# A four-layer graph and expert kernel: second graph product by tokens, one residual add less a transpose, row signalled ahead, new order of the first stage

## The edit

Five things change, four of them in the first stage.

1. The second graph convolution is computed with tokens on the partitions. `B1`, `ctok`, `G2`, `cG2`, `M2`, `relu2` and `B2` go. `U` is h times w2_neigh, `cU` its copy, `V` puts the bias and h times w2_loop into the bank, `W` adds adj times the copy. w2 and b2 are halved once in the preparation.
2. `x1b` does relu, the residual and the add in one operation from that bank. (`x1a` stays, and waits for `apply1` alone.)
3. In a step, `turn` signals its first product (the next row) ahead of the second. A ScalarE item `take` copies the turned matrices, which VectorE did. `h1` takes one sum of squares in place of two; the off-diagonal is computed once at the end.
4. A new `ORDER_A` with seven steps for each pair, and a list `END_A` with the last eight steps, the last pair's behind items, the tables and the tridiagonal's end.
5. The gate's products and the counts move to other banks of PSUM.

```diff
-STEPS_PER_PAIR = STEPS // PAIRS
+STEPS_PER_PAIR = 7
 ORDER_A = steps("""
-h1:0 T1:0 T1:1 rA:0 sq:0 G1:0 cT1:0 h2:0 exp:0 G1:1 x1a:0 fold:0 x1a:1 stat1:0 fcopy:0 prob:0 cT1:1
...
+T1:0 sums:0 G1:0 sq:0 take:0 stat1:0 pos:0 stat1:1 h1:0 h2:0 fold:0 x1a:0 x1a:1 rA:0 aggr1:0 h1:1 cT1:0
+fcopy:0 cG1:0 take:1 sq:1 h2:1 aggr1:1 prob:0 cmp:0 h1:2 h2:2 inv1:0 h1:3 inv1:1 h2:3 x1b:0 h1:4 h2:4
+stat2:0 aggr2:0 h1:5 inv2:0 h2:5 x1b:1 stat2:1 turn:0 G1:1 M1:0 fold:1 T1:1 turn:1 U:0 V:0 exp:0 relu1:0
+fcopy:1 std1:0 sq:2 take:2 cU:0 cG1:1 fcopy:2 std1:1 cT1:1 take:3 sq:3 apply1:0 fcopy:3 relu1:1 sq:4 take:4
+cpre:0 cU:1 fcopy:4 std2:0 sq:5 take:5 apply2:0 fcopy:5 cT2:0 std2:1 take:6 sq:6 apply2:1 fcopy:6 fold:2
+turn:2 M1:1 W:0 fold:3 turn:3 pre:0 U:1 fold:4 turn:4 V:1 W:1 fold:5 T2:0 turn:5 logit:0 aggr2:1 fold:6 T2:1
+cT2:1 turn:6 h1:6 inv2:1 apply1:1 h2:6 logit:1 send:0""")
+END_A = steps("""
+sq:0 h1:0 sums:0 take:0 fold:0 pos:0 turn:0 fold:1 fcopy:0 turn:1 fold:2 h2:0 rA:0 h1:1 h2:1 h1:2 prob:0
+h2:2 cmp:0 h1:3 h2:3 sq:1 take:1 exp:0 fcopy:1 sq:2 take:2 fcopy:2 sq:3 take:3 fcopy:3 sq:4 take:4 cpre:0
+fcopy:4 sq:5 take:5 fcopy:5 take:6 sq:6 turn:2 fold:3 turn:3 pre:0 h1:4 h2:4 h1:5 h2:5 fold:4 turn:4
+counted:0 fold:5 turn:5 fold:6 turn:6 fcopy:6 sq:7 take:7 table:0 h1:6 h2:6 h1:7 h2:7 fold:7 tri:0 send:0
+turn:7 fcopy:7""")
...
 # TensorE
-                elif name == "B1":
+                elif name == "U":
                     pe.wait_ge(s["relu1"], n)
-                    transposes(T[i], work[6 + i]).then_inc(s["B1"], 1)
-                elif name == "G2":
-                    pe.wait_ge(s["ctok"], n)
                     for k in range(BLOCKS):
-                        last = mm(G[i][:, k * P:(k + 1) * P], work[8 + i][:, k * P:(k + 1) * P], adjT[:])
-                    last.then_inc(s["G2"], 1)
-                elif name == "M2":
-                    pe.wait_ge(s["cG2"], n)
-                    mm(HB[i][:], gw[:, 2, :], work[6 + i][:], stop=False)
-                    mm(HB[i][:], gw[:, 3, :], work[4 + i][:], start=False).then_inc(s["M2"], 1)
-                elif name == "B2":
-                    pe.wait_ge(s["relu2"], n)
-                    transposes(T[i], work[8 + i]).then_inc(s["B2"], 1)
+                        last = mm(G[i][:, k * P:(k + 1) * P], work[6 + i][:, k * P:(k + 1) * P], gw[:, 3, :])
+                    last.then_inc(s["U"], 1)
+                elif name == "V":
+                    pe.wait_ge(s["relu1"], n)
+                    mm(HB[i][:], onesb[0:3, :], b0b[:, EXPERTS:EXPERTS + 1, :].broadcast_to([3, BLOCKS, D]), stop=False)
+                    for k in range(BLOCKS):
+                        last = mm(HB[i][:, k * P:(k + 1) * P], work[6 + i][:, k * P:(k + 1) * P], gw[:, 2, :],
+                                  start=False, stop=False)
+                    last.then_inc(s["V"], 1)
+                elif name == "W":
+                    pe.wait_ge(s["cU"], n)
+                    mm(HB[i][:], adjT[:], work[8 + i][:], start=False).then_inc(s["W"], 1)
...
                 elif name == "fold":
                     pe.wait_ge(s["h2"], step + 1)
+                    pe.wait_ge(s["take"], step + 1)
                     mm(E[:, NODES:2 * NODES], red[:, 0:2, :], H[:, 0:NODES]).then_inc(s["fold"], 1)
                 elif name == "turn":
                     pe.wait_ge(s["fcopy"], step + 1)
-                    mm(E[:, 0:NODES], H[:, 0:1].broadcast_to([P, P]), red[:, 1, :])
-                    mm(E[:, 2 * NODES:4 * NODES], H[:], AH_Q).then_inc(s["turn"], 1)
+                    mm(E[:, 0:NODES], H[:, 0:1].broadcast_to([P, P]), red[:, 1, :]).then_inc(s["row"], 1)
+                    mm(turned, H[:], AH_Q).then_inc(s["turn"], 1)
...
 # ScalarE
                 elif name == "sq":
                     act.wait_ge(s["h1"], step + 1)
-                    nc.scalar.activation(hs_[:, 7:8], hs_[:, 2:3], ACT.Sqrt).then_inc(s["sq"], 1)
+                    nc.scalar.activation(norms_[:, step:step + 1], vrow[:, 1:2], ACT.Sqrt, scale=vrow[:, 1:2],
+                                         bias=hs_[:, 1:2]).then_inc(s["sq"], 1)
+                elif name == "take":
+                    act.wait_ge(s["turn"], step + 1)
+                    nc.scalar.activation(hs_[:, 11:12], turned[:, 0:1], ACT.Copy,
+                                         scale=const("below")[:, step:step + 1]).then_inc(s["vcol"], 1)
+                    copy(red[:, 0:3:2, :], turned.rearrange("p (a n) -> p a n", n=NODES)).then_inc(s["take"], 1)
...
 # VectorE
                 elif name == "x1b":
-                    dve.wait_ge(s["B2"], n)
+                    dve.wait_ge(s["W"], n)
                     dve.wait_ge(s["x1a"], n)
-                    V_.scalar_tensor_tensor(xs, tile3(T[i][:]), 0.5, xs, ALU.mult, ALU.add) \
-                        .then_inc(s["x1b"], 1)
+                    V_.scalar_tensor_tensor(xs, tile3(HB[i][:]), 0.0, xs, ALU.max, ALU.add).then_inc(s["x1b"], 1)
...
                 elif name == "h1":
-                    dve.wait_ge(s["turn"], step + 1)
+                    width = NODES - 1 - step
+                    alpha, mnz, sign = (t_[:, step:step + 1] for t_ in (pivots, none_left, signs))
+                    dve.wait_ge(s["row"], step + 1)
                     link(V_.tensor_tensor(vrow[:, 1:NODES], E[:, 1:NODES],
-                                          C[:, bass.ds(CONSTS["strip"][0] + step + 1, NODES - 1)], ALU.mult))
-                    V_.tensor_tensor_reduce(out=scrap[:, 0:NODES - 1], in0=vrow[:, 1:NODES],
-                                            in1=vrow[:, 1:NODES], scale=1.0, scalar=1e-30, op0=ALU.mult,
-                                            op1=ALU.add, accum_out=total).then_inc(s["h1"], 1)
-
-                    link(V_.tensor_tensor_reduce(out=scrap[:, NODES:2 * NODES - 2], in0=vrow[:, 2:NODES],
-                                                 in1=vrow[:, 2:NODES], scale=1.0, scalar=1e-30,
-                                                 op0=ALU.mult, op1=ALU.add, accum_out=sigma))
-                    V_.tensor_copy(diag[:, bass.ds(step, 1)], E[:, 0:1])
-                    take_turned()
-                    V_.tensor_tensor(vcol0, E[:, 2 * NODES:2 * NODES + 1], C[:, bass.ds(CONSTS["below"][0] + step, 1)], ALU.mult)
+                                          const("strip")[:, step + 1:step + NODES], ALU.mult))
+                    left = vrow[:, 2:max(width, 2) + 1]
+                    V_.tensor_tensor_reduce(out=scrap[:, 0:left.shape[1]], in0=left, in1=left, scale=1.0,
+                                            scalar=1e-30, op0=ALU.mult, op1=ALU.add, accum_out=sigma) \
+                        .then_inc(s["h1"], 1)
                     V_.tensor_copy(alpha, vrow[:, 1:2])
-                    V_.tensor_scalar(sign, vrow[:, 1:2], 0.0, 2.0, ALU.is_ge, ALU.mult)
-                    V_.tensor_scalar(minus_nz, sigma, 2e-30, -1.0, ALU.is_gt, ALU.mult)
-                    link(V_.tensor_scalar(nz, sigma, 2e-30, None, ALU.is_gt))
-                    V_.scalar_tensor_tensor(abs_alpha, sign, -1.0, alpha, ALU.add, ALU.mult)
-                    link(V_.scalar_tensor_tensor(snz, sign, -1.0, nz, ALU.add, ALU.mult))
+                    V_.tensor_scalar(twice_positive, vrow[:, 1:2], 0.0, 2.0, ALU.is_ge, ALU.mult)
+                    link(V_.tensor_copy(diag[:, step:step + 1], E[:, 0:1]))
+                    V_.tensor_scalar(mnz, sigma, 2e-30, -1.0, ALU.is_gt, ALU.mult)
+                    V_.tensor_scalar(sign, twice_positive, -1.0, None, ALU.add)
+                    link(V_.scalar_tensor_tensor(abs_alpha, twice_positive, -1.0, alpha, ALU.add, ALU.mult))
                 elif name == "h2":
                     dve.wait_ge(s["sq"], step + 1)
-                    V_.scalar_tensor_tensor(half_vv, nrm, abs_alpha, total, ALU.mult, ALU.add)
-                    link(V_.scalar_tensor_tensor(vrow[:, 1:2], nrm, snz, alpha, ALU.mult, ALU.add))
+                    V_.scalar_tensor_tensor(half_vv, nrm, abs_alpha, nrm, ALU.add, ALU.mult)
+                    link(V_.scalar_tensor_tensor(vrow[:, 1:2], nrm, sign, alpha, ALU.mult, ALU.add))
                     V_.reciprocal(inv, half_vv)
-                    V_.scalar_tensor_tensor(offd[:, bass.ds(step, 1)], vrow[:, 1:2], nz, alpha,
-                                            ALU.mult, ALU.subtract)
+                    dve.wait_ge(s["vcol"], step + 1)
...
```

More of the change, by code:

```diff
@@ L166, with walk_out, walk @@
 BEHIND_C = ("stat2", "aggr2", "std2", "inv2", "apply2", "xT", "cxT", "mean")
-def walk(engine, order, ahead, behind, item, begin=lambda where, it: None, rolled=True):
+def walk_out(order, ahead, behind, end, item):
+    for name, i in order:
+        if name in ahead:
+            item(name, i, 0)
+    for it in range(PAIRS):
+        for name, i in order:
+            if name in ahead:
+                if it + 1 < PAIRS:
+                    item(name, i, it + 1)
+            elif name in behind:
+                if it:
+                    item(name, i, it - 1)
+            else:
```

(73 more changed lines are left out.)

190 lines of the change are left out of this document (89 added, 101 removed).

## The computation

```python
def graph_conv(x, adj, w_loop, w_neigh, b):
    return x @ w_loop + adj @ (x @ w_neigh) + b
def L0_gnn(x):                                  # first stage
    h = relu(graph_conv(x, adj, w1_loop, w1_neigh, b1))
    h = relu(graph_conv(h, adj, w2_loop, w2_neigh, b2))
    return (x + h) * 0.5
x = x + L0_gnn(layernorm(x))
x = x + L0_ffn(layernorm(x))                    # gate, softmax, top 2 of 8 experts
x = x + L1_gnn(layernorm(x))                    # U relu(U^T x W1 + b1) W2 + b2, U = eigh(L_norm)
x = x + L1_ffn(layernorm(x))                    # experts by graph, last layer norm
```

## The kernel as it stood

| | us |
|---|---|
| median of 3 runs | 1102.08 |
| lowest, highest | 1101.41, 1113.65 |
| the profiled execution's own time | 1101.28 |
| its span in the profile | 1099.5 |

### Its profile

One profiled execution on the slowest core, in us unless ns is written; L12 is line 12 of the kernel. 1 busy time (PEld: TensorE's weight loads), 2 busy tenths in 40 slices (PEclk: granted clock), 3 DMA queues, 4 the chain that ended last, 5 costly groups with the idle time before them and its releaser, 6 DMA issues.

```text
span 1099.5 us, 16047 instructions
## 1 busy us (share of the span) xinstructions
PE 708.0 (64%) x3304; PEld 510.1 (46%) x3304; DVE 761.5 (69%) x3701; ACT 486.3 (44%) x1113; POOL 460.1 (42%) x852
## 2 busy tenths in 40 slices
PE   0468667576866762098888889215786159999931
PEld 0346545464554542065555556203453037777621
DVE  2867687776778665147777777676886766666685
ACT  0345344444534431053334335004987016767675
POOL 4003544646355466346666667500000913333234
PEclk9968596777868665588889889557998559999965
DMA  9700100001010000433232332351000000000023
GB/s 261 183 1 1 44 12 33 27 17 41 4 43 14 31 33 25 144 97 99 84 96 89 88 95 84 107 184 56 0 0 0 1 0 1 0 0 0 0 58 95
DMA packets 45621, 58.99 MB, mean 54 GB/s; under 512 B 11307, under 2 KB 28851, under 8 KB 45558
## 3 DMA queue, kind: packets, MB, share of 16 engines
q1 hardware_dynamic: 35222, 34.42, 11.0%
q0 software_dynamic: 10336, 23.89, 6.7%
HBM read 29.99 MB, written 28.29 MB: 53 GB/s over the span
## 4 chain that ended last, share of the span: by engine, by line
DVE 44%; PE 32%; ACT 7%; issue 7%; DMA 2%; POOL 2%; SPq 2%; DVEq 2%; ACTq 0%; POOLq 0%; PEldq 0%
PE bank L624 30%; DVE rec L1377 5%; DVE piv L1375 4%; DVE work L1414 2%; ACT work L1030 2%; ACT work L1103 2%; PE bank L628 2%; POOL placed L554 1%; DVE hs_ L1293 1%; DVE H L1294 1%; DVE vrow L1287 1%; PE bank L633 1%; DVE offd L1289 1%; DVE X L1423 1%; DVE stA L1564 1%
## 5 line engine op out<-in xcount | busy, mean ns | idle before, releaser
L624 PE MATMUL bank<-work,ring 128*128 128x256 f32 (+1 forms) x732 | 225.5, 457 | 11.8 <-DVE work L1714 5.3
L572 POOL DMA_INDIRECT results<-work,result_rows x156 | 150.5, 964 | 103.9 <-DVE work L1414 60.3
L624 PEld LDWEIGHTS bank<-work,ring 128*128 128x128 f32 x732 | 137.0, 199 | 69.8 <-issue 35.9
L554 POOL DMA_INDIRECT placed<-XT,place_rows x128 | 124.6, 973 | 37.9 <-issue 37.9
L911 ACT ACTIVATE work<-bank 128x512 f32<-128x512 f32 x135 | 79.3, 594 | 117.9 <-PE bank L633 96.5
L628 PE MATMUL bank<-C,work 128*128 128x128 f32 x320 | 65.3, 353 | 66.6 <-ACT work L938 26.2
L624 PE MATMUL bank<-H,red 128*128 128x64 f32 x128 | 33.8, 355 | 100.0 <-DVE H L1294 99.9
L594 POOL COPY work<-XT 128x64 f32 x288 | 55.3, 236 | 99.2 <-PE bank L624 84.5
L580 POOL TENSOR_TENSOR X<-X,wide 128x128 f32 x64 | 26.3, 445 | 146.4 <-DVEq L617 146.4
L1714 DVE TENSOR_TENSOR work<-work,slot_gate 128x512 f32<-128x512 f32 x72 | 49.7, 692 | 52.4 <-ACT work L1066 52.4
L628 PEld LDWEIGHTS bank<-C,work 128*128 128x128 f32 x320 | 49.7, 184 | 74.9 <-issue 26.1
(11 more groups left out here) (371 smaller groups left out, 1580.2 us busy)
## 6 DMA issues: line engine op xcount, KB each, us to landing
XT<-placed SPq DMA_DIRECT2D x39, 288.0 KB
total_T<-results SPq DMA_DIRECT2D x16, 512.0 KB, 4.9
placed<-total_T SPq DMA_DIRECT2D x15, 288.0 KB, 3.2
X<-x SPq DMA_DIRECT2D x8, 512.0 KB, 7.4
out<-work SPq DMA_DIRECT2D x16, 256.0 KB, 2.3
results<-work,result_rows POOLq DMA_INDIRECT x156
placed<-XT,place_rows POOLq DMA_INDIRECT x128, 2.3
total_T<-L_ffn_W POOLq DMA_DIRECT2D x1, 1024.0 KB, 6.9
```

Of the source, the lines that this page charges most:

```text
L554: pool.indirect_dma_start(placed, bass.IndirectOffsetOnAxis(at, 0), rows2[p % ROW_BUFS][:, b, :], None) \
L572: pool.indirect_dma_start(results, bass.IndirectOffsetOnAxis(at, 0), work[6 + g % Y_SLOTS][:, j * P:(j + 1) * P], None) \
L624: return nc.tensor.matmul(o, l, r, start=start, stop=stop)
```

## Measured

The edit saved 6.9% of the run time.

| | before | after |
|---|---|---|
| median, us | 1104.09 | 1025.43 |
| runs | 4 | 4 |
| ratio, 95% interval | | 0.931 (0.927 to 0.935) |
| the profiled execution's own time / its span | 1101.28 / 1099.5 | 1024.18 / 1022.4 |
| PE, DVE, ACT, POOL busy, us | 708.0, 761.5, 486.3, 460.1 | 701.5, 713.4, 501.6, 461.6 |

The time fell by 6.9%, by the ratio, which is an estimate over all runs (the two medians alone divide to 0.929). The rows that answer to the earlier trace rows, of the kernel after: groups by line and shape from 60 to 320 us (total us, mean ns | idle before, us). The second sum of squares has no row any more, and the copy of the turned matrices is ScalarE's.

What follows compares the result with a forecast made beforehand. The prediction took a serial chain of 64 tridiagonal steps to bound the first stage. From 1102 us it took 90 for the pairs, added 5 for the tail and 3 for preparation: 1020 us, range 997 to 1047 us.

Steps and rivals of the forecast that it cites:

- The bound of the stage: First stage: a serial chain of 64 tridiagonal steps, 5.91 us each, VectorE idle 1.0 us a step before the row.
- pairs save 90 us: First stage: each of eight pairs of tiles goes from 47.3 to 36 us, 90 us saved in all.
- the tail costs 5: End of the first stage: eight leftover steps at 4.2 us run beside the existing 45 us chain; 5 us booked.
- the preparation 3: Before the first stage's steps: a longer preparation, booked at 3 us.
- The list of what a step loses: Tridiagonal step: second product 0.62 us, copy 0.28, one sum of squares 0.22, small column operations 0.2; giving 4.6 us.
- 0.76 us a step: Steps within pairs: with some savings hidden and other work given back, a step goes from 5.91 to 5.15 us.
- The eighth step: Each pair: seven steps at 5.15 us make 36 us, in place of eight making 47.3; eight left for the end.
- The transposes: First stage on TensorE: 160 transposes cost 33.5 us, 5.0 us a pair, and two thirds of them go.
- The order: Pairs: in-order engines wait for each other, a pair stays 47 us, tail grows 12 us, 1114 us; chance of slower 0.02.

## Afterwards

### Why the prediction came out near, and which of its steps failed

The forecast was 1020 us, in 997 to 1047 us; the kernel took 1025.43 us. The direction, the stage and the sum held. Several of the terms did not hold for the reasons given.

**The main cause.** The first stage ends 75.5 us earlier because a pair of tiles takes 36.9 us in place of 47.6 us. That gain has two halves of about the same size. One is the cheaper tridiagonal step: put alone into the kernel before it gave a ratio of 0.964 and ended the stage 36.9 us earlier, and taken back out of the changed kernel it cost 35.2 us. The other half is the new graph product, seven steps a pair and the new order together: with the old step kept, these three gave a ratio of 0.962 and ended the stage 40.3 us earlier. The two add up (36.9 + 40.3 = 77.2 us, measured 75.5). Inside the second half the parts depend on each other: seven steps a pair alone and the new product alone gained nothing, and what each is worth depends on which is added first. The parts added one after the other (a pair from comparison to comparison, mean of five; the third column is where the first expert transposes start):

| kernel | pair, us | transposes start, us | ratio |
|---|---|---|---|
| before | 47.6 | 466.3 | 1 |
| + new step | 43.2 | 429.5 | 0.964 |
| + seven steps a pair | 41.4 | 423.4 | 0.960 |
| + new graph product | 39.7 | 412.0 | 0.947 |
| + new order: the whole change | 36.9 | 390.8 | 0.931 |
| seven steps a pair alone | 47.6 | 478.1 | 1.004 |
| new graph product alone | 49.6 | 484.0 | 1.013 |
| whole change with the old step | 40.9 | 426.0 | 0.962 |
| whole change with eight steps a pair | 41.0 | 416.6 | 0.953 |
| whole change with the row signalled late | 38.0 | 403.3 | 0.936 |

Between 0.964 and 0.960 the intervals overlap, so the time does not show that seven steps in the old order help; by the traces they end the stage 6.0 us earlier. The new order without the other parts, and the whole change without the new graph product, were not run.

**The bound of the stage.** The prediction said that a serial chain of steps bounds the first stage, and that VectorE, idle for 1.0 us a step before the row, does its own work for the rest. VectorE was busy for 234.87 of those 319 us, 4.35 us a step, so 0.5 us a step more went in other waits. And a pair with one step fewer was as long, so in the old order the chain of steps was not the only bound.

**The three terms of the sum.** The prediction said that pairs save 90 us, the tail costs 5 and the preparation 3. The rows of VectorE's read of a step's row give each: the first at 38.51 us before and 41.74 us after, so 3.2 us for the preparation. Eight pairs took 64 steps at (413.96 - 38.51) / 63 = 5.96 us, 381.4 us, and now take from 41.74 to 333.30 us for 56 steps, 291.6 us: 89.8 us saved. From there to the first expert transposes it was 46.4 us and is 57.5 us: 11 us, not 5. That is the mis-sized term of the sum, and its 6 us are about the miss of the time. The last pair's gate and comparison stand between the eight left steps now, and the comparison starts 11.6 us after the row of the first left step, where it used to start 1.2 us after the last step's end.

**The list of what a step loses.** The prediction listed 0.62 us for the second product, 0.28 for the copy, 0.22 for one sum and 0.2 for small operations, 1.32 us together. At the end of the stage, where steps run undisturbed, the old step takes 5.35 us and the new one 4.02 us: 1.33 us. With the row signalled late it takes 4.61 us, so the second product is 0.59 us. The list was right in size and wrong as a saving: woven into the pairs only 0.55 to 0.57 us a step arrive, and of the early row 0.16 to 0.19 us. Which of the copy, the second sum and the small operations gives the rest was not isolated. The prediction discounted it to 0.76 us a step for everything that the change does, and that is close to what a step's share of a pair lost (5.96 to 5.21 us), in part by the new order, to which it gave no term.

**The eighth step.** The sum took a pair as steps times length, so that a step less is 5 us less. In the old order this failed: seven steps alone left the pair at 47.6 us, since the eighth had stood in a hole, in which VectorE otherwise waits for the gate's products and for the next pair's first products (20.6 us of such waits in 260 us, 0.5 us with the eighth step there). With the new step the same edit gave 1.8 us a pair. In the new order it gave 4.1 us (41.0 to 36.9 us), still short of the 5.

**The transposes.** The prediction counted two thirds of 5.0 us a pair as saved; how much of that went into its 5.15 us a step it did not say. Alone, the new product made the pair 2.0 us longer; beside the new step and seven steps a pair, 1.7 us shorter. That the second is a gain and the first a loss is measured; why was not isolated, though a lower granted clock goes with the first (0.69 against 0.73 before).

**The order.** The prediction named it as the danger and gave it no term of gain. Added last, it is worth 2.9 us a pair (39.75 to 36.85), 21.1 us of the stage, 1.6 points. The wait for the gate's products at the seam goes (19.9 us in 260 in the old order, 0.0 in the new one), the waits for a step's row are 13.8 us less, and the wait of the residual add x1b for the new product is 20.7 us more.

Two errors thus cancelled, which was luck: too much given to the step's own list and to the step taken out, nothing to the order. That the pairs saved 89.8 us where 90 were booked does not confirm the terms inside it.

### What to carry to other kernels

Where in-order engines weave two chains, a time divided by a count is no price: the kernel with one step fewer in each pair was as long, and the step came to cost its tail length (4.1 us a pair, 4.02 us in the tail) only after other waits had gone. List what an iteration loses, measure its undisturbed length where the kernel runs it alone (here 5.35 to 4.02 us in the tail), and do not book all of that where it is woven (here 0.57 of 1.33 us arrived). Before moving work out of a loop, look at what the engines wait for in the place that it leaves. To compare variants of one stage, compare where that stage ends in the trace: a wait elsewhere can hide several microseconds of it in the time.

### What the runs showed of the hardware

Packing the engines more tightly did not lift TensorE's clock. It is busy for 83% of the stage in place of 67%, and the mean granted clock is 0.74 against 0.73. But the wide products got slower. Before, from 60 to 320 us, and then after:

```profile
L624 PE MATMUL bank<-work,gw 128*128 128x512 f32 x81 | 39.4, 606 | 2.0 <-ACT work L911 1.8
```

```profile
L651 PE MATMUL bank<-work,gw 128*128 128x512 f32 x56 | 43.5, 925 | 0.0
```

606 ns became 925 ns for the same shape. These are means over two lengths: such a product took 592 ns in most cases of the kernel before, where none was over 700 ns, and 1061 ns in many cases after, which is what it takes in stretches at a granted clock of 0.50. It is the new order that does it: the changed kernel in the old order has 611 ns (seven steps alone 664 ns), and with the new order and the old step 914 ns. In the windows of the kernel after, three neighbouring stretches of 3 us show the granted clock at 0.50, which is 1.2 GHz, with TensorE busy for nearly all of each; just ahead of them it had been idle for more than half of one:

```profile
218.00:221.00 3.00, 1.21 (x6) 1.21 (x7) 2.83 (x19) 2.06 (x6) 2.39 (x3) 0.66 0.19 62
221.00:224.00 3.00, 3.00 (x15) 2.87 (x14) 1.38 (x13) 2.58 (x8) 2.08 (x4) 0.50 0.14 49
224.00:227.00 3.00, 2.91 (x14) 2.72 (x13) 2.83 (x12) 0.77 (x3) 2.39 (x3) 0.50 0.14 52
227.00:230.00 3.00, 2.78 (x13) 2.78 (x14) 2.01 (x19) 2.16 (x6) 2.39 (x3) 0.50 0.21 74
```

So fewer products can take as long: TensorE's busy time per pair went from 32.0 to 30.6 us only (215.64 x 36.9 / 260), with 16 transposes of a pair and one of TensorE's four items of that graph product gone.

A higher granted clock goes with a shorter pair. Two neighbouring pairs of the kernel after do the same items (columns as in the windows above): 37.25 us at a granted clock of 0.73, 34.42 us at 0.80, with VectorE busy for 26.9 us in both.

```profile
194.96:232.21 37.25, 31.38 (x146) 23.76 (x145) 26.93 (x166) 22.13 (x62) 24.09 (x39) 0.73 0.09 31
232.21:266.63 34.42, 28.72 (x146) 21.97 (x145) 26.91 (x167) 22.15 (x62) 23.75 (x38) 0.80 0.09 33
```

A one-column operation of VectorE took 0.97 us where its median is 0.149 us. The timeline of the kernel after, with GpSimd's operation beside it:

```profile
347.10 0.97 DVE L1325 SCALAR_TENSOR_TENSOR hs_<-hs_,pivots 128x1 f32<-128x1 f32 x1
```

```profile
346.79 1.26 POOL L528 TENSOR_TENSOR pairs<-pairs 128x512 f32<-128x512 f32 x1
```

Both end at about 348.06 us: the small operation came back when GpSimd's was through. The Trainium skill, "SBUF — State Buffer", section "SBUF: two separate sides", says that a VectorE operation with two inputs in SBUF and a GpSimd operation that reads SBUF share one port pair, and that the later one waits for the whole of the other. The two rows agree. It happens in every pair: 8 of the 64 operations of that row took 0.38 to 0.97 us, and with other rows counted, 21 VectorE operations up to 345 us were longer than the median of their row, by 11.1 us in all (in the kernel before 14 operations and 13.7 us up to 420 us), and each of them ended within 0.1 us of the end of a GpSimd operation.

Behind the stage the same thing costs far more. GpSimd adds a bias to `X` in a row of tensor operations of 0.45 us each, one behind the other. One VectorE operation with both inputs in SBUF meets that row. In the kernel after it took 9.95 us:

```profile
794.83 9.95 DVE L1708 TENSOR_TENSOR pairs<-rd,C 128x256 f32<-128x256 f32 x1
```

```profile
794.59 9.90 POOL L605 TENSOR_TENSOR X<-X,wide 128x128 f32 x24
```

It ended when the last of 24 GpSimd operations had ended, and not when the first had, so here VectorE waited for a whole row of them. What was one operation in the pairs was a row of 24 here. With the row signalled late, the same operation took 0.49 us in the midst of the same GpSimd work:

```profile
807.48 0.49 DVE L1708 TENSOR_TENSOR pairs<-rd,C 128x256 f32<-128x256 f32 x1
```

```profile
807.25 1.04 POOL L605 TENSOR_TENSOR X<-X,wide 128x128 f32 x2
```

TensorE's wait behind it is 14.67 us in the one and 6.13 us in the other. Seven of the ten traced kernels, the kernel before among them, have the long form, and three the short one: the row signalled late, the changed kernel in the old order, and the new graph product alone. Executions of one kernel lie apart by about as much (1038.3 and 1046.2 us for the changed kernel in the old order), but with one trace of each kernel it is not shown that this is the reason, nor what decides between the two forms.
